# A convolution with a gated recurrence: four 64x64 corners of the array, full-height evacuation, normalisations on ScalarE

### What is the reference?

```python
def _L0_conv_ref(x, conv_w, conv_b, h0):        # conv_w (192, 64, 3, 3)
    y = conv_general_dilated(x, conv_w, strides (1, 1), padding 1) + conv_b
    f_gate, i_gate, h_tilde = split(y.reshape(B, T, 3 * 64, 32, 32), 3, axis=2)
    diff = f_gate - i_gate
    log_f = log_sigmoid(diff); log_i = log_f - diff
    # h_t = sigmoid(diff) * h_{t-1} + sigmoid(-diff) * g(h_tilde), along T, in logarithms
    ...                                          # g(v) = v + 0.5 for v >= 0, else sigmoid(v)
def _L1_conv_ref(x):
    m = x.sum(axis=1) != 0                       # a mask for each pixel, over channels
    ...                                          # masked mean and variance of each channel over
    out = where(m, x / sqrt(var + 1e-3), x)      # the whole batch; pixel (0, 0) is set apart
def _gn(v, G=32):                                # group norm: two channels to a group, per image
    return (v - m) / sqrt(s + 1e-5)
x = x + _L0_conv_ref(_gn(x), conv_w, conv_b, h0)
x = x + _L1_conv_ref(_gn(x))
```

### What was edited?

The convolution reads XH and XL directly. Each tap becomes four matmuls of 64x64, one for each corner of the array: the two halves of the contraction rows hold two images, and the two halves of the columns write to the two halves of PSUM's partitions. A unit is now one part (forget or hidden) of one half of the pixels for all four images, in 27 taps (high x high, low x high, high x low) of four corners. So an evacuation instruction covers 128 partitions and 512 pixels of both tiles, and the recurrence, the addition to x and the second statistics go by halves of the pixels instead of by tiles. The operand copies and U, Z and V go; three PSUM pairs stand where two stood; XH, XL have two slots. For the corners' sake the images of tile 1 are loaded in the other order (halves exchanged) into the new buffer XA for the first norm, beside the load into X. Both normalisations move from VectorE to ScalarE as scale and bias, for which GpSimd makes two more columns. The order of the work on TensorE, ScalarE and VectorE changes with it. Twelve groups stay resident for the output pass instead of eight, and six instead of ten are fetched early.

```diff
-LAST = 4
+LAST = 8
 RESIDENT = XRING + LAST
-LOOP_END = GROUPS - 8
-EARLY = 10
+LOOP_END = GROUPS - RESIDENT
+EARLY = 6
...
-PASSES = ([("parts", 0, t, t) for t in (4, 0, 1, 2, 3, 5, 6, 7, 8)] + [("rows", 1, t, t + 3) for t in range(3)]
-          + [("columns", 1, 6, 7), ("parts", 1, 8, 8)])
+TAP_ORDER = (4, 0, 1, 2, 3, 5, 6, 7, 8)
+
+
+PASSES = [(wpart, xpart, t) for wpart, xpart in ((0, 0), (0, 1), (1, 0)) for t in TAP_ORDER]
...
         XN = sb("XN", [128, TILES, PX])
-        XH = sb("XH", [128, TILES, PP], f16)
-        XL = sb("XL", [128, TILES, PP], f16)
-        U = sb("U", [128, 8, PP], f16)
-        Z = sb("Z", [128, 8, SIDE * PAD], f16)
-        V = sb("V", [128, 8, SIDE * PAD], f16)
+        XH = sb("XH", [128, 2 * TILES, PP], f16)
+        XL = sb("XL", [128, 2 * TILES, PP], f16)
...
-        conv = ctx.enter_context(nc.psum_tensor("conv", [128, 2, PX], f32))
+        conv = ctx.enter_context(nc.psum_tensor("conv", [128, 3, PX], f32))
...
+        def raw_tile(g, k):
+
+            return XA[:, g.slot(2), :] if k else x_tile(g, 0)
+
+        def pixels(t, h):
+
+            return t[:, :, h * HALF:(h + 1) * HALF]
+
+        def x_pixels(g, h):
+            slot = TILES * x_slot(g)
+            return pixels(X[:, slot:slot + TILES, :], h)
+
+        def bank_pair(part, h):
+
+            return 0 if part == 0 else 1 + h
...
-            def copies(g):
-
-                if not g.exists():
-                    return
-                wait_all((s["xl_ready"], g.value(TILES, TILES)),
-                         (s["conv_done"], (g + -2).value(4, 4)))
-                n, used, below = SIDE * PAD, SIDE * PAD - 2, 2 * PAD
-                for image in range(2):
-                    done, slot = copied[g.slot(2)][image], operand_slot(g, image, 0)
-                    both, of = slice(slot, slot + TILES), rows_of(image)
-                    sp.dma_start(U[0:CH, both, :], XH[of, :, :]).then_inc(done, 16)
-                    sp.dma_start(U[CH:128, both, :], XL[of, :, :]).then_inc(done, 16)
-                    sp.dma_start(Z[0:CH, both, 0:n], XH[of, :, 0:n]).then_inc(done, 16)
-                    sp.dma_start(Z[CH:128, both, 0:n], XH[of, :, PAD:PAD + n]).then_inc(done, 16)
-                    sp.dma_start(V[0:CH, both, 0:used], XH[of, :, below:below + used]).then_inc(done, 16)
-                    sp.dma_start(V[CH:128, both, 0:used], XH[of, :, below + 1:below + 1 + used]).then_inc(done, 16)
+                for half in range(2):
+                    sp.dma_start(XA[rows_of(half), g.slot(2), :], step_of(x_v[2 + half], g))\
+                        .then_inc(loaded[g.slot(XRING)], 16)
...
             def step(g):
-                copies(g + 1)
+                store(g + -1)
                 store_mask(g + -2)
-                store(g + -1)
+                spread_mask(g + -2)
                 load(g + 3)
-                spread_mask(g + -2)
...
-            def unit(g, k, image):
-
-                if not g.exists():
-                    return
-                if k == 0:
-                    wait(pe, copied[g.slot(2)][image], g.round(2, 16 * COPIES, 16 * COPIES))
-                wait(pe, s["evac_done"], g.value(4, 2 * k + image - 1))
-                slot = operand_slot(g, image, k)
-                for p, (operand, _, tap, other) in enumerate(PASSES):
-                    (ky, kx), (ky2, kx2) = divmod(tap, 3), divmod(other, 3)
-                    above = 2 if operand == "columns" else 0
-                    padded = dict(parts=U, rows=Z, columns=V)[operand][:, slot, :].rearrange("p (a b) -> p a b", b=PAD)
-                    left, right = int(kx == kx2 == 0), SIDE - int(kx == kx2 == 2)
-                    for h in range(2):
-                        top, bottom = h * ROWS, (h + 1) * ROWS
-                        if h == 0 and ky == ky2 == 0:
-                            top += 1
-                        if h == 1 and ky == ky2 == 2:
-                            bottom -= 1
-                        last = mm(square(conv[:, image, :])[:, top:bottom, left:right], wst[:, p, :],
-                                  padded[:, top + ky - above:bottom + ky - above, left + kx:right + kx],
-                                  start=(p == 0), stop=(p == len(PASSES) - 1))
+            f_due, hid_due = pe.alloc_register("f_due"), pe.alloc_register("hid_due")
+
+            def wait_due(semaphore, due, g, known):
+
+                if g.i is None:
+                    wait(pe, semaphore, known)
+                else:
+                    pe.wait_ge(semaphore, due)
+                    pe.reg_add(due, due, 1)
+
+            def unit(g, part, h):
+
+                if not g.exists():
+                    return
+                pair = conv[:, bank_pair(part, h), :]
+                top_row, outs = h * ROWS, slice(CH * part, CH * (part + 1))
+                for n, (wpart, xpart, tap) in enumerate(PASSES):
+                    ky, kx = divmod(tap, 3)
+                    top, bottom = int(h == 0 and ky == 0), ROWS - int(h == 1 and ky == 2)
+                    left, right = int(kx == 0), SIDE - int(kx == 2)
+                    for k, from_half, to_half in ((0, 0, 0), (0, 1, 1), (1, 0, 1), (1, 1, 0)):
+                        to = pair[rows_of(to_half), k * HALF:(k + 1) * HALF]
+                        source = (XH, XL)[xpart][rows_of(from_half), TILES * g.slot(2) + k, :]
+                        last = mm(square(to)[:, top:bottom, left:right],
+                                  wst[rows_of(from_half), TAPS * wpart + tap, outs],
+                                  source.rearrange("p (a b) -> p a b", b=PAD)[
+                                      :, top_row + top + ky:top_row + bottom + ky, left + kx:right + kx],
+                                  start=(n == 0), stop=(n == len(PASSES) - 1))
                 last.then_inc(s["conv_done"], 1)
...
             def step(g):
+
+                if g.exists():
+                    wait(pe, s["xl_ready"], g.value(TILES, TILES))
+                    wait_due(s["f_done"], f_due, g, g.value(2, 0))
                 unit(g, 0, 0)
+                if g.exists():
+                    wait_due(s["hid_done"], hid_due, g, g.value(2, -1))
                 channel_sums(g + -2)
+                unit(g, 1, 0)
+                if g.exists():
+                    wait_due(s["f_done"], f_due, g, g.value(2, 1))
                 unit(g, 0, 1)
-                unit(g, 1, 0)
+                if g.exists():
+                    wait_due(s["hid_done"], hid_due, g, g.value(2, 0))
                 average(g)
                 unit(g, 1, 1)
...
+            def normal(g, k):
+
+                if not g.exists():
+                    return
+                wait(act, s["r_ready"], (g + -2).value(1, 3))
+                wait(act, s["xl_ready"], g.value(TILES, k - TILES + 1))
+                nc.scalar.activation(XN[:, k, :], raw_tile(g, k), ACT.Identity, scale=norm[:, 1, k:k + 1],
+                                     bias=norm[:, 2, k:k + 1]).then_inc(s["xn_ready"], 1)
+
             def high(g, k):

                 if not g.exists():
                     return
                 wait(act, s["xn_ready"], g.value(TILES, k + 1))
-                before = g + -1
-                for image in range(2):
-                    wait(act, copied[before.slot(2)][image], before.round(2, 16 * COPIES, 16 * COPIES))
-                nc.scalar.activation(inner(XH, k), square(XN[:, k, :]), ACT.Copy).then_inc(s["xh_ready"], 1)
-
-            def gates(g, k, image):
-
-                if not g.exists():
-                    return
-                wait(act, s["conv_done"], g.value(4, 2 * k + image + 1))
-                wait(act, s["h_ready"], g.value(TILES, k - TILES + 1))
-                to, a, b = rows_of(image), slice(0, CH), slice(CH, 128)
-                nc.scalar.activation(F[to, k, :], conv[a, image, :], ACT.Sigmoid, bias=bias[a, :], scale=unscale[a, :])
-                nc.scalar.activation(S[to, k, :], conv[b, image, :], ACT.Sigmoid, bias=bias[b, :], scale=unscale[b, :])
-                nc.scalar.activation(Tc[to, k, :], conv[b, image, :], ACT.Identity, bias=bias_half[b, :],
-                                     scale=unscale[b, :]).then_inc(s["evac_done"], 1)
+                wait(act, s["conv_done"], (g + -2).value(4, 4))
+                nc.scalar.activation(inner(XH, g, k), square(XN[:, k, :]), ACT.Copy).then_inc(s["xh_ready"], 1)
+
+            def forget(g, h):
+
+                if not g.exists():
+                    return
+                wait(act, s["conv_done"], g.value(4, 2 * h + 1))
+                wait(act, s["h_ready"], g.value(2, h - 1))
+                nc.scalar.activation(pixels(F, h), halves(conv[:, bank_pair(0, h), :]), ACT.Sigmoid,
+                                     bias=both[:, 0, 1:2], scale=both[:, 0, 0:1]).then_inc(s["f_done"], 1)
+
+            def hidden(g, h):
+
+                if not g.exists():
+                    return
+                wait(act, s["conv_done"], g.value(4, 2 * h + 2))
```

(230 more changed lines are left out.)

63 lines of the change are left out of this document (28 added, 35 removed).

### Where does the old version spend its time?

How to read it: one execution, slowest core, us unless ns; L and a number is a source line. 1 busy time by engine, 2 the same in 40 slices (tenths; PEclk the granted TensorE clock), 3 DMA queues, 4 the chain that set the end, 5 groups by cost and what they waited for, 6 DMA issues and landing times.

```text
span 2210.2 us, 27329 instructions
## 1 busy us (share of the span) xinstructions
PE 1822.1 (82%) x8114; PEld 761.2 (34%) x8114; DVE 1943.6 (88%) x2808; ACT 1387.8 (63%) x1348; POOL 789.2 (36%) x402
## 2 busy tenths in 40 slices
PE   4999999999999998999999999899999995343333
PEld 2444344334433443433343434343344342000000
DVE  4799999999999999999999999999999997675666
ACT  3656666666666666666666666666666664675666
POOL 3344444444444444444444444444444442000000
PEclk9999999999999999999999999999999997555555
DMA  8899898888888988888888988898998875999999
GB/s 188 196 218 212 211 213 211 213 212 210 213 211 214 216 207 209 213 211 213 209 213 211 213 209 214 209 214 208 219 214 186 177 156 170 371 240 382 422 420 333
DMA packets 185331, 507.43 MB, mean 230 GB/s; under 512 B 21648, under 2 KB 55440, under 8 KB 171088
## 3 DMA queue, kind: packets, MB, share of 16 engines
q1 hardware_dynamic: 185296, 507.01, 88.8%
HBM read 162.33 MB, written 126.35 MB: 131 GB/s over the span
## 4 chain that ended last, share of the span: by engine, by line
DVE 62%; issue 12%; DMA 9%; POOL 7%; SPq 4%; PE 3%; ACT 1%; DVEq 1%; POOLq 0%; ACTq 0%
DVE S L802 11%; DVE F L803 11%; DVE Y L839 8%; DMA MK<-mask_dram 8%; DVE Tc L800 6%; POOL pw L698 5%; DVE bn L741 3%; DVE bn L757 3%; DVE bn L742 3%; DVE bn L756 3%; DVE Y L821 3%; DVE XN L790 2%; DVE MK L813 2%; SPq L440 2%; PE conv L491 1%
## 5 line engine op out<-in xcount | busy, mean ns | idle before, releaser
L491 PE MATMUL conv<-U,wst 128*128 128x496 f16 (+3 forms) x5120 | 1211.9, 389 | 5.5 <-DMA V<-XH 5.5
L491 PEld LDWEIGHTS conv<-U,wst 128*128 128x128 f16 x5120 | 507.3, 101 | 665.8 <-issue 107.7
L682 POOL TENSOR_TENSOR XL<-XN,XH 128x1024 f16<-128x1024 f32 x128 | 345.4, 2720 | 253.6 <-ACT XH L581 253.6
L600 ACT ACTIVATE Y<-Y 128x1024 f32<-128x1024 f32 x128 | 135.3, 1057 | 464.1 <-DVE Y L821 464.1
L590 ACT ACTIVATE F<-conv,bias,unscale 64x1024 f32<-64x1024 f32 x256 | 307.4, 1201 | 128.1 <-PE conv L491 123.4
L491 PE MATMUL conv<-Z,wst 128*128 128x496 f16 (+1 forms) x1536 | 382.3, 385 | 0.0
L698 POOL TENSOR_TENSOR pw<-ve,power 128x4 f32<-128x4 f32 x67 | 124.8, 1862 | 656.8 <-DVE ve L782 656.8
L691 POOL TENSOR_TENSOR X<-X,H 128x1024 f32<-128x1024 f32 x128 | 302.2, 2361 | 158.8 <-DVE H L805 158.8
L591 ACT ACTIVATE S<-conv,bias,unscale 64x1024 f32<-64x1024 f32 x256 | 307.5, 1201 | 3.4
L592 ACT ACTIVATE Tc<-conv,bias_half,unscale 64x1024 f32<-64x1024 f32 x256 | 304.4, 1189 | 0.0
L839 DVE TENSOR_SCALAR Y<-X,norm 128x1024 f32<-128x1024 f32 x128 | 222.7, 1779 | 73.5 <-POOL norm L700 42.7
(11 more groups left out here) (111 smaller groups left out, 1296.2 us busy)
## 6 DMA issues: line engine op xcount, KB each, us to landing
Z<-XH SPq DMA_DIRECT2D x256, 272.0 KB, 5.4
V<-XH SPq DMA_DIRECT2D x256, 271.5 KB, 5.4
X<-in_x SPq DMA_DIRECT2D x128, 512.0 KB, 6.2
x_dram<-X SPq DMA_DIRECT2D x56, 1024.0 KB, 4.5
X<-x_dram SPq DMA_DIRECT2D x46, 1024.0 KB, 9.9
U<-XH SPq DMA_DIRECT2D x128, 289.0 KB, 5.3
U<-XL SPq DMA_DIRECT2D x128, 289.0 KB, 5.3
MB<-mask_dram SPq DMA_DIRECT2D x128, 256.0 KB, 6.9
```

The source lines that it names most:

```text
L491: last = mm(square(conv[:, image, :])[:, top:bottom, left:right], wst[:, p, :], padded[:, top + ky - above:bottom + ky - above, left + kx: ...
L682: nc.gpsimd.tensor_tensor(inner(XL, k), square(XN[:, k, :]), inner(XH, k), ALU.subtract)\
```

### What were the times without the change?

| what | before |
|---|---|
| time, median of 3 (lowest to highest) | 2211.4 us (2208.19 to 2215.22) |
| span of the profiled execution (its own time) | 2210.2 us |
| TensorE matmul busy | 1822.1 us, 82% |
| VectorE busy | 1943.6 us, 88% |
| ScalarE busy | 1387.8 us, 63% |
| GpSimd busy | 789.2 us, 36% |
| DMA moved | 507.43 MB, mean 230 GB/s |
| chain that ended last, by engine | VectorE 62%, issue 12%, DMA 9%, GpSimd 7% |

### What was expected?

A ring bounds the kernel: VectorE 22.0 + root 1.93 + ScalarE 7.2 = 31.1 us, 32.9 with a collision. Over 64 groups, 2.4 to 4.2 us more each give 2,365 to 2,480; predicted 2,430 us, between 2,280 and 2,600.

### What happened to the run time?

Run time went up by 12.5%.

The changed kernel took 2,494.4 us (median of 4 runs, 2,494.0 to 2,494.6) beside 2,210.3 us for the kernel before on the same chip: a ratio of 1.125, interval 1.120 to 1.131. It is 284 us slower, inside the forecast range and 64 us above the forecast. The profiled execution spans 2,492.6 us.

The account below looks back on a forecast made before the run.

Parts of the forecast that it names:

- the ring: VectorE's group, GpSimd's root, ScalarE's normalisations and evacuation, then VectorE's next group, in sequence: 31.1 us, or 32.9 with a masking-product collision.
- VectorE's own work: VectorE's busy time per group: 27.2 us before, less 5.2 for both normalisations, leaving 22.0.
- the collision: On VectorE, one masking product meeting GpSimd's addition goes from 1.22 to 2.96 us, as the recurrence's products do.
- The root: GpSimd's reciprocal root, between VectorE's variance and ScalarE's normalisations, counted at 1.93 us.
- The six ScalarE operations: ScalarE operations following GpSimd's root, counted at 1.20 us each, 7.2 us together.
- the forecast's 22.0: VectorE's work in us per group once both normalisations, 5.2 us, are taken off it.
- the four corners of TensorE run at once: TensorE's 27 rounds take about as long as 28 passes before; if corners ran serially, time far above the range.
- The rival of the forecast: Recurrence's two slow products miss GpSimd: 3.5 us less, ring 27.6, time 2,140 us; faster by over 0.3% given 0.15.

### Why was the prediction right, and where it was short?

The main cause of the slowdown is an order, not a load. Moving both normalisations to ScalarE put VectorE's variance, GpSimd's reciprocal root, four ScalarE normalisations, the evacuation of the second hidden half, and VectorE's next group one behind the other. The ring has 33.15 us where a group took 28.7, and VectorE idles 8.6 us in each. With the hidden half evacuated ahead of the normalisations, and of those the second norm first, the changed kernel took 2,214.0 us, 0.9995 of the kernel before; nothing but ScalarE's order was changed for it. That order acts in two ways: VectorE waits less, and its own busy time falls from 24.3 to 23.1 us a group, because GpSimd's making of XL (the low part of x) no longer meets the recurrence.

- The forecast said that VectorE's own work falls by the normalisations and that this doesn't help, since it waits. Right: its busy time in 300 us fell from 284.5 to 220.1, and the time rose by 284 us. With the normalisations put back on VectorE alone, its busy time rose to 280.8 us of 300 and the kernel took 2,380.7 us, 114 us less. The other 170 us stayed, so the move to ScalarE is not the whole of it: VectorE still stood idle 1.7 us for the root, and a masking product still met GpSimd's addition. No run took this remainder apart.
- The forecast put the ring at 31.1 us, or 32.9 if a masking product meets GpSimd's addition. It does: 3.39 us beside the addition, 1.22 without. With the statistics put between the two, it is 1.22 again and the kernel took 2,376.1 us. The Trainium skill, "GPSIMD Engine Reference", section "1. Specifications", says that GpSimd shares its SBUF interfaces with VectorE and contends with VectorE instructions that run in a 2-port mode or have two SBUF inputs; the product has two, the statistics have one, and the trace agrees: half a tile's statistics took 0.68 to 0.69 us beside the addition and 0.67 to 0.68 without it. A single large input is no protection as such: with the normalisations back on VectorE, one of them took 2.83 us beside the addition and the next, without it, 0.80. Whether it ran in a 2-port mode no trace here shows.
- The price of the collision was mis-sized a little: 1.74 us was taken from the recurrence's products, and 2.17 came. The forecast's 2,430 us lay between the ring with and without the collision; with it, 2,480 was the forecast's own sum, 14 us from the measured 2,494.
- The root was taken as 1.93 us; it took 1.01, and with the small multiplies behind it 1.7. The six ScalarE operations were taken as 7.2 us and took 6.85. These two misses cancel part of VectorE's, whose work came to 24.6 us where the forecast's 22.0 and the collision make 23.7.
- The forecast assumed that the four corners of TensorE run at once, with no row to show it. They do: 36 matmuls start in 1.97 us at a granted clock of 1.00 (2.4 GHz), four in the 0.22 us that one full-array matmul had before. TensorE isn't on the ring: with a third of the taps left out the kernel took 2,491.9 us, and TensorE only waited longer.
- The rival of the forecast, recurrence products that no longer meet GpSimd, didn't come in the changed kernel: in each group one pair still took 2.97 and 3.07 us beside the making of XL. It came with the hidden half evacuated ahead of the normalisations, where both took 1.22 on average.

What the forecast did not see is a second ring behind the first. With the hidden half alone moved ahead, I expected some 2,050 us, and the kernel took 2,313.6: the load of x waits for the second norm, which frees its buffer, and VectorE then waited 3.1 us a group for the load. Moving the second norm ahead cut that wait to 0.9 us a group and the time by 99.6 us. Not settled is what holds that last kernel at 28.9 us a group; its trace puts TensorE on the chain, partly at a lower clock behind a wait of about 2 us. TensorE's work alone is not it: in that kernel's last groups, whose loads wait for no second norm, TensorE is busy for 125.0 of 125 us at a granted clock of 1.00 (2.4 GHz), and a group takes 25.05 us, under the 28.7 of the kernel before.

### What carries over to other kernels?

Before work is moved to an engine that has time, draw the loop through the engines' program orders: what stands behind the moved work in the new engine's queue now waits for everything that the moved work waits for. Here the ring showed as waits of several engines that were equal in every period while none was full, and its period was the sum of its pieces, so each piece could be priced. Put what the slowest consumer needs ahead of what has a whole period of slack, and look for the next ring, and for what now runs beside what, before counting on the gain.

### What did the runs show of the hardware?

- A wait of TensorE can cost clock, too. In the group shown it waited 6.4 us, and the next nine taps took 3.8 us at a granted clock of 0.50 (1.2 GHz) instead of 1.97 at 1.00 (2.4 GHz). In seven of the nine groups from 1,000 to 1,300 us it waited 5.0 to 7.9 us there, and the mean granted clock of the stretch was 0.90; with a third of the taps left out, and waits of up to 11.5 us, it was 0.82. Not every wait is followed by this: with the normalisations back on VectorE nine taps behind a wait of 3.3 us took 1.98 us at 1.00.
- The corner matmuls are many: 28,601 matmul records for 8,114. The queue of instruction transfers moved 4.03 MB in 246 packets where it had moved 0.26 MB in 16, and once in four groups, the length of the loop's body, TensorE stands for 2.2 to 3.3 us in front of a corner matmul without a releaser; between 400 and 1,000 us the kernel before has no such stop. In TensorE's timeline of the changed kernel:

```profile
414.55 3.40 PE L482 MATMUL conv<-XH,wst 64*64 64x512 f16 x36 [3.27 <-issue]
```

```profile
546.72 3.79 PE L482 MATMUL conv<-XH,wst 64*64 64x512 f16 x36 [2.67 <-issue]
```

That these stops are the fetching of instructions is a guess from where they lie; no run tested it. In the changed kernel they don't lengthen the ring, which TensorE's matmuls aren't on.
- GpSimd's root over 128x4 took 1.93 us before and 1.01 after. Before, VectorE's second masking product ran beside it in the timeline (from 1110.81 us, the root from 1110.96); after, VectorE stands still then. That this makes the difference wasn't tested.
- Where VectorE and GpSimd meet, the lengths fit the one waiting for the other. In the group shown, VectorE's second masking product started at 1122.81 us and ended 1.08 us after GpSimd's addition (1121.69 to 1125.12 us), close to the 1.22 us that it takes alone; the addition, begun beside the first product, was itself 1.07 us longer than the 2.36 us beside statistics. Even a tiny copy was held: with the hidden half ahead of the normalisations, one of 128x11 numbers took 2.02 us from 1108.92 us and ended as GpSimd ended the making of XL (5.57 us from 1105.35); it took 0.16 us in the changed kernel. No run tested this reading.
